# The top network's contracts, additions and relus moved to other steps of the loop

### What does this kernel compute?

```python
for idx, (W, b) in enumerate(params):
    z = jnp.einsum('bhd,bkd,hks->bsd', x0, xk, W) + b[None, :, None]
    z = jax.nn.relu(z)
    if idx != n_layers - 1:
        half = z.shape[1] // 2
        xk = z[:, :half, :]
        direct.append(z[:, half:, :])
    else:
        direct.append(z)
z = jnp.sum(jnp.concatenate(direct, axis=1), axis=-1)      # 1024 x 256
h = jnp.concatenate([z, dense_ctx], axis=1)                # 1024 x 272
h = jnp.maximum(h @ W_top1 + b_top1, 0.0)                  # 512 wide
h = jnp.maximum(h @ W_top2 + b_top2, 0.0)                  # 256 wide
y = h @ W_top3                                             # 1 wide
```

### Which lines change?

The top network's pieces get new steps. The three tables name a step (layer, j) and what stands behind it; a batch's pieces in layer 2 belong to its tile `end`, those in layer 1 to the tile after it.

| piece | before (layer 2 of tile `end`) | after |
|---|---|---|
| PE `mlp1` halves 0 and 1 | j = 2, 4 | layer 2, j = 1, 5 |
| DVE additions 0 and 1 | j = 4, 6 | layer 2, j = 7; layer 1, j = 2 |
| ACT relus of the `mlp1` halves | j = 3, 5 | layer 2, j = 7; layer 1, j = 2 |
| PE `mlp2` | j = 6 | layer 2, j = 9 |
| ACT relus of `mlp2` | j = 7 | layer 1, j = 6 |
| PE `mlp3` | j = 8 | layer 1, j = 3 |
| ACT copy of the result | j = 9 | layer 1, j = 9 |

The batches end at tiles 8, 16, 24, 30 and 32 (before: 8, 16, 24, 31, 32), so the last one has 64 samples (before: 32). The last batch still runs behind the loop. The left operand of the next tile is written to the shared bank once the result of the batch has been copied out.

```diff
@@ -42,7 +42,10 @@
 PASSING = [(la, j) for la, j in ALL if KINDS[la][j] == "D"]
 SPLIT = [(la, j) for la, j in ALL if KINDS[la][j] != "W"]
 KEPT_RING, PASSING_RING, HIGH_RING, LOW_RING = 4, 2, 4, 4
-BATCHES = [(0, 8), (8, 16), (16, 24), (24, 31), (31, 32)]
+BATCHES = [(0, 8), (8, 16), (16, 24), (24, 30), (30, 32)]
+TOP_STEPS = {(2, 1): 0, (2, 5): 1, (2, 9): 2, (1, 3): 3}
+ADD_STEPS = {(2, 7): 0, (1, 2): 1}
+RELU_STEPS = {(2, 7): 0, (1, 2): 1, (1, 6): 2, (1, 9): 3}
 BATCH_MAX = max(b - a for a, b in BATCHES) * SAMPLES
 HALVES = HID1 // 256
 DENSE_PARTS = HID1 // 128
@@ -72,6 +75,10 @@
 def user_before(users, ring, k, what):
     tile, n = divmod(len(users) * k + users.index(what) - ring, len(users))
     return (tile, *users[n]) if tile >= 0 else None
+
+
+def batches_ending(k, la):
+    return [b for b, (_, end) in enumerate(BATCHES[:-1]) if end == (k if la == 2 else k - 1)]
 
 
 def batch_of(k):
@@ -450,14 +457,24 @@
                                             start=(c == 0), stop=(c == HID2 // 128 - 1))
                 last.then_inc(s_y, 1)
 
+            def top(k, la, j):
+                step = TOP_STEPS.get((la, j))
+                for b in batches_ending(k, la):
+                    if step in (0, 1):
+                        mlp1(b, step)
+                    elif step == 2:
+                        mlp2(b)
+                    elif step == 3:
+                        mlp3(b)
+
             def period(k):
-                ended = [b for b, (_, end) in enumerate(BATCHES) if end == k]
                 for j in range(PAIRS):
                     first(k, 1, j)
                     if j < LAG:
                         second(k - 1, 2, PAIRS - LAG + j)
                     else:
                         second(k, 1, j - LAG)
+                    top(k, 1, j)
                 for j in range(PAIRS - LAG, PAIRS):
                     second(k, 1, j)
                 contract0(k + 1)
@@ -465,15 +482,7 @@
                     first(k, 2, j)
                     if j >= LAG:
                         second(k, 2, j - LAG)
-                    for b in ended:
-                        if j == 2:
-                            mlp1(b, 0)
-                        if j == 4:
-                            mlp1(b, 1)
-                        if j == 6:
-                            mlp2(b)
-                        if j == 8:
-                            mlp3(b)
+                    top(k, 2, j)
 
             pe.wait_ge(s_dense, 2 * 16)
             pe.wait_ge(s_written[0], 16)
@@ -567,14 +576,13 @@
                 nc.vector.tensor_tensor(z, z, dense_part[:, 2 * half:2 * half + 2, first:end], ALU.add).then_inc(s_added, 1)
 
             def layer(k, la):
-                ended = [b for b, (_, end) in enumerate(BATCHES) if end == k]
                 for j in range(PAIRS):
                     product(k, la, j)
                     if j >= VECTOR_LAG:
                         subtract(k, la, j - VECTOR_LAG)
-                    for b in ended:
-                        if la == 2 and j in (4, 6):
-                            add_dense(b, j // 2 - 2)
+                    if (la, j) in ADD_STEPS:
+                        for b in batches_ending(k, la):
+                            add_dense(b, ADD_STEPS[la, j])
                 for j in range(PAIRS - VECTOR_LAG, PAIRS):
                     subtract(k, la, j)
 
@@ -613,6 +621,8 @@
                 else:
                     act.wait_ge(s_sides[k % 2], (BLOCKS + 1) * 16 * ((k + 1) // 2))
                     act.wait_ge(s_prod[0], 2 * k)
+                for b in batches_ending(k - 1, 1):
+                    act.wait_ge(s_yr, b + 1)
                 nc.scalar.activation(spare_ps[0:PAIR_ROWS, 0, :], left_sb[0:PAIR_ROWS, k % 2, :], ACT.Copy).then_inc(s_left, 1)
 
             def round_high(k, la, j):
@@ -692,27 +702,29 @@
                 act.wait_ge(s_y, b + 1)
                 nc.scalar.activation(y_sb[:, first_column:first_column + n], spare_ps[0:1, 0, 0:n], ACT.Copy).then_inc(s_yr, 1)
 
+            def top(k, la, j):
+                step = RELU_STEPS.get((la, j))
+                for b in batches_ending(k, la):
+                    if step in (0, 1):
+                        mlp_relu1(b, step)
+                    elif step == 2:
+                        mlp_relu2(b)
+                    elif step == 3:
+                        mlp_out(b)
+
             def period(k):
-                ended = [b for b, (_, end) in enumerate(BATCHES) if end == k]
                 for j in range(PAIRS):
                     round_high(k, 1, j)
                     if j == 4:
                         take_z2(k - 1)
+                    top(k, 1, j)
                 take_left(k + 1)
                 take_z1(k)
                 for j in range(PAIRS):
                     round_high(k, 2, j)
                     if j == 3:
-                        for b in ended:
-                            mlp_relu1(b, 0)
                         take_z0(k + 1)
-                    for b in ended:
-                        if j == 5:
-                            mlp_relu1(b, 1)
-                        if j == 7:
-                            mlp_relu2(b)
-                        if j == 9:
-                            mlp_out(b)
+                    top(k, 2, j)
 
             act.wait_ge(s_wsplit, 2 * 16)
             for la in (1, 2):
```

### What did one profiled run look like?

The page is one execution under the profiler, slowest core; times in us unless marked ns, Lnnn a source line. Parts: engine busy times, 40 slices in busy tenths (PEclk is TensorE's granted clock), DMA queues, the critical chain, the costliest instruction groups (busy, mean ns, idle before and its releaser), DMA issues.

```text
span 1264.3 us, 12570 instructions
## 1 busy us (share of the span) xinstructions
PE 1213.5 (96%) x4164; PEld 777.7 (62%) x4164; DVE 1123.1 (89%) x974; ACT 679.7 (54%) x782; POOL 994.8 (79%) x612
## 2 busy tenths in 40 slices
PE   3899999999999999999999999999999999999997
PEld 1466666666656666666666666666665666666665
DVE  2589999999988999999997999999998899999973
ACT  2365555556644556555555555555654456655543
POOL 6688888888876988888886888888886698885552
PEclk9899999999999999999999999999999999999998
DMA  7977766676665775776666576667665577677310
GB/s 224 341 290 287 263 230 236 249 285 240 230 224 176 279 279 200 271 273 238 231 232 237 215 259 229 239 250 284 241 231 218 178 282 264 220 267 266 116 59 1
DMA packets 82322, 295.03 MB, mean 233 GB/s; under 512 B 11583, under 2 KB 21567, under 8 KB 56528
## 3 DMA queue, kind: packets, MB, share of 16 engines
q1 hardware_dynamic: 72016, 291.58, 61.9%
q0 software_dynamic: 10240, 2.64, 2.2%
HBM read 291.55 MB, written 52.24 MB: 272 GB/s over the span
## 4 chain that ended last, share of the span: by engine, by line
PE 61%; DVE 21%; issue 7%; ACT 4%; DMA 3%; POOL 2%; DVEq 0%; SPq 0%; ACTq 0%; POOLq 0%
PE z_ps L390 22%; PE z_ps L373 14%; DVE kept L524 11%; PE z_ps L410 8%; PE z_ps L397 8%; PE z_ps L398 7%; DVE low L534 6%; DVE passing_ps L524 4%; ACT high L627 4%; DMA x_rows<-x0c 2%; POOL gathered L332 2%; PE spare_ps L440 1%; PE spare_ps L430 1%; PE spare_ps L431 1%; DMA x0t<-x0t 1%
## 5 line engine op out<-in xcount | busy, mean ns | idle before, releaser
L343 POOL TENSOR_TENSOR low<-kept,high 128x1024 fp32r<-128x1024 f32 x288 | 688.9, 2409 | 172.0 <-ACT high L627 138.1
L524 DVE TENSOR_TENSOR kept<-x_rows,z_ps 128x1024 f32<-128x1024 f32 x448 | 532.9, 1213 | 56.0 <-ACT z_ps L630 53.0
L397 PE MATMUL z_ps<-high,w_high 128*128 128x512 f32 x960 | 406.1, 423 | 22.7 <-ACT high L627 21.5
L627 ACT ACTIVATE high<-kept 128x1024 fp32r<-128x1024 f32 x288 | 305.4, 1060 | 226.6 <-DVE kept L524 217.9
L398 PE MATMUL z_ps<-high,w_low 128*128 128x512 f32 x960 | 379.5, 395 | 0.0
L332 POOL DMA_INDIRECT gathered<-in_table,index_sb x320 | 305.7, 955 | 83.4 <-issue 67.7
L410 PE MATMUL z_ps<-low,w_high 128*128 128x512 f32 x960 | 349.4, 446 | 0.0
L390 PE MATMUL z_ps<-kept,w_whole 128*128 128x512 f32 x640 | 301.4, 593 | 2.8 <-DVE kept L524 2.8
L534 DVE TENSOR_TENSOR low<-passing_ps,high 128x1024 fp32r<-128x1024 f32 x192 | 234.3, 1220 | 27.9 <-ACT high L627 16.5
L397 PEld LDWEIGHTS z_ps<-high,w_high 128*128 128x128 f32 x960 | 181.6, 189 | 112.4 <-ACT high L627 57.1
L410 PEld LDWEIGHTS z_ps<-low,w_high 128*128 128x128 f32 x960 | 181.0, 189 | 90.9 <-issue 61.2
(11 more groups left out here) (24 smaller groups left out, 167.6 us busy)
## 6 DMA issues: line engine op xcount, KB each, us to landing
x_rows<-x0c SPq DMA_DIRECT2D x160, 1024.0 KB, 5.2
right_sb<-x0t SPq DMA_DIRECT2D x31, 1792.0 KB
x0c<-x0t SPq DMA_DIRECT2D x64, 640.0 KB, 9.3
left_sb<-x0t SPq DMA_DIRECT2D x96, 80.0 KB
x0t<-x0t SPq DMA_DIRECT2D x32, 234.0 KB, 3.0
gathered<-in_table,index_sb POOLq DMA_INDIRECT x320
x0t<-gathered SPq DMA_DIRECT2D x32, 80.0 KB, 2.9
kept<-in_w_split SPq DMA_DIRECT2D x1, 1024.0 KB, 9.9
```

Of the source, the lines that this page charges most:

```text
L343: nc.gpsimd.tensor_tensor(low_of(k, la, j), product_of(k, la, j), high_of(k, la, j).bitcast(f32), ALU.subtract).then_inc(s_low_gpsimd[la], 1)
L397: nc.tensor.matmul(z, w_high[la][:, 2 * i + n, :], moving, start=(j == 0 and n == 0), stop=False)
L524: nc.vector.tensor_tensor(product_of(k, la, j), rows, xk, ALU.mult).then_inc(s_prod[la], 1)
L627: nc.scalar.activation(high_of(k, la, j), product_of(k, la, j), ACT.Copy).then_inc(s_high[la], 1)
```

### How fast was the old version?

| | before |
|---|---|
| median of 3 runs | 1267.77 us |
| profiled execution, its time | 1266.16 us |
| its span in the profile | 1264.3 us |
| PE busy | 1213.5 us (96%) |
| DVE busy | 1123.1 us (89%) |
| ACT busy | 679.7 us (54%) |
| POOL busy | 994.8 us (79%) |
| one full `mlp2` on PE (16 matmuls, 256 columns) | 3.47 us |
| one `contract0` on PE (14 matmuls) | 6.01 us |
| one W step on PE (4 matmuls, L390) | 1.72 us |
| `high` part of a P or D step on PE (4 matmuls, L397 and L398) | 0.92 us |
| `low` part of such a step on PE (2 matmuls, L410) | 0.46 us |
| one relu of the top network on ACT, mean | 428 ns |
| one addition of the dense part on DVE, median | 699 ns |

### Did it help?

The kernel now needs 2.2% more time.

| | before | after |
|---|---|---|
| median of 4 runs each, in one comparison | 1267.42 us (1264.77 to 1268.83) | 1294.05 us (1291.25 to 1296.97) |
| ratio to before | | 1.0216, 95% interval 1.0201 to 1.0231 |
| span of the profiled execution | 1264.3 us | 1295.2 us |
| mean granted clock of TensorE | 0.992 | 0.979 |

The kernel became 26.6 us slower. Two lines of the page after: busy time of the engines, and the clock that TensorE was granted in 40 slices of the span.

The account below looks back on a forecast made before the run. TensorE, busy 96% of the span, was taken to bound the kernel where the change acts; 11.4 us for three batches, about 2 for the fourth, 0.3 for the last and 3 for the clock led to 1284 us, range 1272 to 1300.

Parts of the forecast that it names:

- The pauses: In each batch TensorE waits for relus: some 3 us at mlp2 (2,9), 4 us at mlp3 (1,3).
- The cost of a batch without the clock: Each full batch in the loop costs 14.1 us against 10.3: 7.8 matmuls, 3 and 4 waiting, less 0.7 slack.
- The fourth batch and the last: Fourth batch leaves the last layer but pays the same in tile 31, about +2 us; wider last batch +0.3 us.
- The clock: TensorE's matmuls may slow after the new pauses, as after one ahead of the last layer; 3 us added.
- The way to the other side: ScalarE gets far enough ahead that both pauses vanish; time about 1255 us; chance of faster 0.09.

### Why was the prediction right in its direction and mechanism, and too low?

The main cause of the measured outcome: the change put `mlp2` at step (2,9) and `mlp3` at (1,3) of TensorE's queue, while the relus that they need stand in ScalarE's queue behind roundings that come about 3 and 4 us later. TensorE, which bounds the kernel, sat idle for about 2.9 and 3.6 us in each batch, and its clock fell after seven of these eight pauses (to 0.68 over `mlp2` of the first batch, to 0.53 behind its `mlp3`). With only these two contracts moved behind their relus, to (1,2) and (1,7), and all else of the change kept, the kernel took 1255.86 us: 38 us less than the change as made (1294.05), and 12 us less than before it. Of these 38 us the lower clock makes about 10.5: with the pauses left in place but filled with matmuls the kernel took 1283.58 us.

- **The pauses.** Forecast were some 3 us ahead of `mlp2` and 4 us ahead of `mlp3`, each from when a rounding on ScalarE ends and when TensorE comes to the step. The trace after has 2.94 and 3.60 us in the first batch. This step held.
- **The cost of a batch without the clock.** Forecast were 14.1 us (7.8 of matmuls, 7 of pauses, less 0.7 of slack) against 10.3 before. With the two pauses filled by matmuls that add zeros, so that the clock stayed at 1.00, the three full batches cost 14.0 us each over an ordinary tile of 36.26 us. This held too, though the agreement within 0.1 us is closer than that of its terms: in the kernel after the two pauses together were 0.5 us shorter than the 7 us of the forecast.
- **The fourth batch and the last.** Forecast were about 2 us for the fourth, which leaves the last layer but pays its pauses in tiles 30 and 31. From the layer 0 contract in tile 30 to the end of layer 2 the kernel before took 65.05 us, the one with filled pauses 67.91 us: 2.9 us. With the new batch ends alone it took 63.89, so the batch one tile earlier, with 192 columns in place of 224, won 1.2 us and the pauses cost 4.0. The changed kernel took 71.97, and there the clock is in it. The last batch, with 64 samples, cost 0.7 us more, where 0.3 was forecast. In all, the new batch ends without the new steps changed nothing that can be measured (1267.03 us, ratio 0.9981 to 1.0006).
- **The clock: the term that was mis-sized.** The prediction added 3 us for the whole kernel, "if the clock falls like this after the new pauses". Measured by filling the pauses it was 10.5 us (1294.05 less 1283.58), and somewhat more, since the fill makes `mlp2` start 0.3 us later in each batch. In the first batch `mlp2` at 0.68 of the clock took 5.41 us in place of 3.45, and behind `mlp3` eight matmuls ran at 0.43 us in place of 0.23, after one of 0.73. The trace before had a price for this: behind one pause four matmuls took 2.71 us in place of 1.72. But the 3 us were an allowance for the whole kernel, not that price counted for eight pauses and for the stretch behind each. With 10.5 us in place of 3, and the other terms as forecast (11.4 + 2 + 0.3), the sum gives about 1292 us; the forecast was 1284, range 1272 to 1300, and the median 1294.05.
- **The way to the other side.** If ScalarE came far enough ahead that both pauses vanish, about 1255 us were forecast, from 3.2 us won in each batch. In this change ScalarE doesn't come far enough ahead. The kernel in which TensorE comes later instead, with both contracts moved, took 1255.86 us, and its full batches took 43.6 us from one layer 0 contract to the next, 3.0 us less than before.

The Trainium skill, "TensorE: Matmul & The Clock Gate", section "What's actually happening", says that the array's clock passes through a gate set by how busy TensorE has lately been, so that it has a full and a half rate. The traces agree: behind the pauses the matmuls of 512 columns took 0.23 us or 0.43 us with few between, a granted clock of 1.00 against one near 0.5 (the levels of 2.4 and 1.2 GHz), and filling the pauses with matmuls kept it at 1.00. The same page, section "HAM oscillation — how this bites in real kernels", tells of a loop in which a wait for data lets the clock drop in every round; here it is the wait for a relu, the clock dropped behind seven of eight such waits, and the drop makes 10.5 of the 38 us that lie between the changed kernel and the one without pauses.

### What carries over to other kernels?

When work is spread over a loop, write down for each piece when its input is ready on the producing engine and when the consuming engine arrives at the new step, in the time of one period; a consumer that stands ahead of its producer's step costs its bounding engine the difference in every round. Here the same spreading was worth 12 us or cost 27 us, depending on two steps in one table. An idle stretch of TensorE has two prices, the stretch and the slow matmuls behind it; filling the pause with matmuls that add zeros tells them apart in one run.

### What did the runs show of the hardware that was not expected?

The same pause doesn't always bring the same clock: `mlp2` after 2.94 us of waiting took 5.41 us in the first batch, and after 2.92 us of waiting 3.72 us in the second, where the granted clock of the stretch was 1.00. In the trace of the kernel after (start and duration in us; in brackets the idle time before and what ended it; of the second batch the first seven matmuls):

```profile
387.10 5.41 PE L447 MATMUL spare_ps<-hidden,top_sb 128*128 128x256 f32 x16 [2.94 <-ACT hidden L640]
...
695.56 1.78 PE L447 MATMUL spare_ps<-hidden,top_sb 128*128 128x256 f32 x7 [2.92 <-ACT hidden L640]
```

What decides it stays open; it makes the batches of one execution unequal (54.67, 51.62 and 53.30 us), while those with filled pauses or none agree within 0.03 us. And the time up to the first batch differs by some 3.5 us between executions of the same instructions (357.87 us in the kernel before, 361.38 us with the new batch ends alone), which is more than the difference of 0.25 us over all ordinary tiles; so single spans are compared by their intervals inside the loop.
